# Layer 1 of a mixture-of-experts and attention block: one fused stage per group of batches, gates by tanh, and expert results weighted by ScalarE and added by GpSimd

## The chip, the core and the metric

The kernel runs on one core of a Trainium2 chip. Its time is in device microseconds (us) of that core, the median of several runs; lower is better. Engines: TensorE (PE; its weight loads PEld), VectorE (DVE), ScalarE (ACT), GpSimd (POOL) and SyncE (SP), which only issues DMAs. The granted clock of TensorE is 1.00 at 2.4 GHz and 0.50 at 1.2 GHz.

## The reference, cut to what matters

For x of 4 batches x 2048 rows x 256 columns, float32:

```python
x = x + 0.5 * ffn(layernorm(x))        # layer 0
x = x + attention(layernorm(x))
x = x + 0.5 * ffn(layernorm(x))        # layer 1

def ffn(x):                            # 16 experts of 128, top 2, and a shared expert of 256
    w, e = top2(x @ router_w.T + router_bias); w = softmax(w)
    routed = sum_k w[k] * ((silu(x @ gate[e[k]]) * (x @ up[e[k]])) @ down[e[k]])
    return routed + (silu(x @ sh_gate.T) * (x @ sh_up.T)) @ sh_down.T

def attention(x):                      # 16 heads of 16
    first, rest = x[:, :256], x[:, 256:]
    comp = mean_of_4_rows(relu(first @ W1 + b1) @ W2 + b2)        # 64 rows
    return concat(causal_self_attn(first), cross_attn(rest, comp))
```

## The kernel before, in words

Work goes by pairs of 128-row tiles (256 rows): 8 pairs a batch, 32 in all. `make_plan` writes the order of stages by hand, and each engine runs through them with its own instruction order, written out in one function per engine and stage. `fence` makes an engine wait at a stage's start until the others have ended the stage before.

- **T**, tokens of one batch: load a pair's rows, layer norm (`statistics`, `layer_norm` L1037 ff.: a chain of 17 small operations, each waiting for one before), turn them on TensorE, router logits, the shared expert's gate and up products in three float32r passes (`three`, L1446 to L1448), silu (L778), product (L994), down product (L1506), sum (L1001), store. While batch b runs, the routing of batch b-1 is worked out beside it: `route_slots` on VectorE, tables of places and pages by GpSimd (`build`, L729 and L731, 32 pairs of them), inverted by TensorE (`invert`, L1462), then `list_slots`.
- **E**, experts of one or two parts (a part is one or two or three batches): GpSimd gathers rows by list (L714), TensorE does gate, up and down, ScalarE stores results by slot.
- **A**, attention of one batch of layer 0's result: `ready` on VectorE (L1266, L1271) adds the two gathered and weighted expert results to the rows and takes statistics; layer norm for two pairs at a time; the first pair of a batch is the **self** pair (context keys and values, compressed keys and values, causal self-attention in 16 half-heads, L1677 ff.), the other seven are **cross** pairs (turn rows, queries, scores, maxima L1321, maxima turned L1435, scores turned less the maxima L1824 and L1725, exp L873, values L1842, sums, `norm` L1334 to L1342, output product L1668, `add` L1348, store). Scores use four banks of PSUM, 2 to 5. GpSimd gathers the expert results two pairs ahead (L647).
- **C**: the final sums of the last batch.

Order: T0 for four batches, E0, then for batches 0 to 2 A and T1 in turn, E1 of part 0 (batches 0 and 1), A and T1 of batch 3, E1 of parts 1 and 2, C. A stage may carry `last`: the final sums of finished batches, for each pair `last_pair` on GpSimd (store the sum of two before, wait for it, load the rows L672, four gathers L647) and `last_sum` on VectorE. The attention of batch 3 carries 16 such pairs, two a step.

## Time and profile before

| | us |
|---|---|
| median of 3 runs (2019.04 to 2025.05) | 2020.66 |
| the profiled execution's own time | 2017.39 |
| its span | 2015.7 |
| attention and token stages of batches 0 to 2 | 755.5 |
| attention of batch 3 with 16 final pairs, its tokens | 307.8 |

The two last lines run from TensorE's last matmul of one expert stage to its first of the next. How to read the rows: a timeline line has start, duration, engine, line, operation, out<-in, count and in brackets the idle time before it and who ended it; a group has count, busy us, mean ns of one, then the idle time before and its releasers. A line of the view by stretches has the stretch and its length, busy us and count for PE, PEld, DVE, ACT and POOL, then TensorE's granted clock, the DMA share and GB/s.

### The profile page before, as it was taken

How to read it: one execution, taken by the hardware profiler on the slowest of the kernel's cores; microseconds unless marked ns; L12 is line 12 of the kernel's file. 1: busy time of each engine (PE TensorE's matmuls, PEld its weight loads, DVE VectorE, ACT ScalarE, POOL GpSimd, SP SyncE). 2: the span in 40 equal slices, each digit the busy share in tenths (PEclk: the TensorE clock that was granted, in tenths of full speed). 3: DMA queues.
4: the chain of work that ended last, by engine and by line, in shares of the span. 5: the costliest groups of instructions: out<-in, count | busy, mean ns of one | idle time of the engine just before them, and what ended most of it. 6: DMA issues, size and time to landing. Idle time of an engine off the chain costs nothing.

```text
span 2015.7 us, 35866 instructions
## 1 busy us (share of the span) xinstructions
PE 1529.2 (76%) x11418; PEld 1302.9 (65%) x11419; DVE 1047.2 (52%) x3253; ACT 622.3 (31%) x1254; POOL 872.7 (43%) x1108
## 2 busy tenths in 40 slices
PE   4797788999967778777687777989786545799540
PEld 4787678999955557555575555879654435799530
DVE  4657547444453654546645466534446546474322
ACT  2333224444422323223222222244322112244210
POOL 4563486666621200210073100776433652866646
PEclk9898799999967779677796777999876667899775
...
GB/s 116 225 110 69 74 80 148 170 170 171 174 91 27 53 68 99 54 35 25 63 110 64 32 22 69 79 151 169 170 53 79 127 152 87 90 158 183 155 137 172
DMA packets 166003, 215.73 MB, mean 107 GB/s; under 512 B 18800, under 2 KB 143856, under 8 KB 165872
## 3 DMA queue, kind: packets, MB, share of 16 engines
...
## 4 chain that ended last, share of the span: by engine, by line
PE 59%; POOL 13%; DVE 13%; issue 7%; DMA 5%; ACT 4%; ACTq 0%; DVEq 0%; POOLq 0%; SPq 0%
PE bank L1446 8%; PE bank L1435 8%; PE bank L1447 7%; PE bank L1448 7%; PE bank L1585 7%; PE bank L1506 4%; DMA out<-normalised_rows 3%; PE bank L1768 2%; POOL normalised_rows L647 2%; POOL queries_high L731 2%; POOL gathered_last_results L647 2%; DVE score_maxima L1321 2%; PE bank L1824 2%; PE bank L1842 2%; POOL rows_and_results L714 2%
## 5 line engine op out<-in xcount | busy, mean ns | idle before, releaser
L714 POOL DMA_INDIRECT rows_and_results<-normalised_by_token,rows_of_slots x336 | 319.0, 949 | 183.1 <-PE bank L1435 106.5
L647 POOL DMA_INDIRECT gathered_results<-slot_results,slot x128 | 121.6, 950 | 419.5 <-DVE combined_rows L1271 280.7
L1219 DVE TENSOR_TENSOR rows_transposed_low<-bank,rows_transposed_high 128x512 fp32r<-128x512 f32 x168 | 115.9, 690 | 253.1 <-ACT rows_transposed_high L804 253.1
L1446 PE MATMUL bank<-expert_gate_up_high,rows_transposed_high 128*128 x672 | 206.4, 307 | 39.2 <-DVE rows_transposed_low L1219 38.4
L729 POOL TENSOR_SCALAR keys_high<-iota,place_in_page_of_choice 128x128 fp32r<-128x128 f32 x96 | 57.4, 598 | 344.6 <-DVE place_in_page_of_choice L1158 337.0
L1447 PE MATMUL bank<-expert_gate_up_low,rows_transposed_high 128*128 x672 | 191.0, 284 | 0.0
L1448 PE MATMUL bank<-expert_gate_up_high,rows_transposed_low 128*128 x672 | 190.8, 284 | 0.0
L1585 PE MATMUL bank<-expert_down,hidden_work 128*128 x672 | 179.4, 391 | 0.7
L1446 PE MATMUL bank<-rows_transposed_high,shared_gate_up_high 128*128 128x256 f32 x512 | 158.7, 310 | 0.3 <-DVE hidden_work L994 0.3
L1446 PEld LDWEIGHTS bank<-expert_gate_up_high,rows_transposed_high 128*128 128x128 f32 x672 | 129.8, 193 | 43.4 <-issue 42.7
L1447 PE MATMUL bank<-rows_transposed_low,shared_gate_up_high 128*128 128x256 f32 x512 | 152.3, 297 | 0.0
L1448 PE MATMUL bank<-rows_transposed_high,shared_gate_up_low 128*128 128x256 f32 x512 | 151.9, 297 | 0.0
L1435 PE MATMUL bank<-identity,hidden_work 128*128 128x128 f32 x464 | 95.8, 305 | 69.9 <-ACT hidden_work L758 57.7
L819 ACT ACTIVATE rows_and_results<-bank 128x512 f32<-128x512 f32 x168 | 100.4, 598 | 150.8 <-PE bank L1585 150.8
L804 ACT ACTIVATE rows_transposed_high<-bank 128x512 fp32r<-128x512 f32 x168 | 100.4, 598 | 142.8 <-ACT rows_and_results L819 97.7
L1447 PEld LDWEIGHTS bank<-expert_gate_up_low,rows_transposed_high 128*128 128x128 f32 x672 | 130.0, 193 | 0.0
L1448 PEld LDWEIGHTS bank<-expert_gate_up_high,rows_transposed_low 128*128 128x128 f32 x672 | 129.0, 192 | 0.0
L1585 PEld LDWEIGHTS bank<-expert_down,hidden_work 128*128 128x128 f32 x672 | 116.8, 194 | 18.5 <-issue 8.8
L1435 PE MATMUL bank<-identity,rows_and_results 128*128 128x128 f32 x672 | 105.3, 281 | 26.8 <-DMA rows_and_results<-normalised_by_token,rows_of_slots 26.8
L1506 PE MATMUL bank<-shared_down,hidden_work 128*128 128x256 f32 x512 | 121.1, 380 | 0.0
L758 ACT ACTIVATE normalised_rows<-rows_and_results,minus_mean_by_deviation,rstd 128x256 f32<-128x256 f32 x128 | 68.7, 592 | 163.8 <-DVE minus_mean_by_deviation L1074 156.1
L731 POOL TENSOR_SCALAR queries_high<-iota,page_of_choice,token_of_batch_plus_one 128x48 fp32r<-128x48 f32 (+2 forms) x192 | 115.3, 601 | 0.0
...
## 6 DMA issues: line engine op xcount, KB each, us to landing
...
```

Of the source, the lines that this page charges most:

```text
L647: gp.indirect_dma_start(into[:, t, k, :], None, ys[part], bass.IndirectOffsetOnAxis(ap=slot[:, b, k, 2 * i + t:2 * i + t + 1], axis=0))\
L714: gp.indirect_dma_start(rows[:, i % NS, t, :], None, norm_d, bass.IndirectOffsetOnAxis(ap=listed[:, page:page + 1], axis=0))\
L731: gp.tensor_scalar(page_one[n % BUILT][:, 0:width], iota_f[:, 0:width], pagef[:, k, t:t + 1], token_f[:, t:t + 1], ALU.is_equal, ALU.mult) ...
L804: act.activation(flat(xt_h[:, k]), bank[k][:], ACT.Copy)\
L819: act.activation(flat(outs[:, s]), bank[6 + s % 2][:], ACT.Copy)\
L1219: dve.tensor_tensor(flat(xt_l[:, k]), bank[k][:], flat(xt_h[:, k]).bitcast(F32), ALU.subtract)\
L1435: return pe.transpose(out_, in_, ident[:])
L1446: pe.matmul(out_, lh, rh, start=first, stop=False)
L1447: pe.matmul(out_, lh, rl, start=False, stop=False)
L1448: return pe.matmul(out_, ll, rh, start=False, stop=last)
L1506: m = pe.matmul(bank[6 + s % 2][:, t * D:(t + 1) * D], work[:, 1 + i % 2, h, t * P:(t + 1) * P], sd[:, h, :], start=h == 0, stop=h == SH / ...
L1585: m = pe.matmul(bank[6 + k][:, t * D:(t + 1) * D], ht[:, k, t * P:(t + 1) * P], ed[:, ds(e, 1), :].rearrange("p a d -> p (a d)"), start=Tr ...
```

## The change

The stages A and T1 of one batch become a stage **F** for a list of batches: (0, 1, 2) and (3). Its steps f run over all their pairs and four more; step f works on the attention of pair f and the tokens of pair f-3 (turned in the step of f-2), on all engines. The sums of attention are kept in SBUF as the tokens' input, instead of a store and a load. One layer-norm chain per step serves the row pair f+2 and the token pair f-2. Silu becomes (tanh(x/2) + 1) x, the product with up follows as a second operation, and the half is taken in the final factor, 0.25. The weighting of gathered results goes to ScalarE (`weigh`, four operations), the two additions to GpSimd (`combine`). Scores and self-attention use banks 2 and 3 in turns instead of 2 to 5, since 4 and 5 hold the gate and up products and the down product; the output product goes to bank 7. Scratch tiles lie in `ed`, the experts' down weights, which are loaded anew at the start of each E1 stage. The routing of the batches in F is worked out in eight steps each, in four of which GpSimd builds eight table pairs, TensorE inverts them and VectorE adds them to the list (first step of batch 0: f=11, of batch 1: f=19; of batch 2: f=0 of the second F). A final pair in F has one buffer for its gathered results.

The core of the diff (indentation taken out, parts of one function together; `maxima`, `scores` and `scores_turned` by halves of two banks are shown by their calls and by one wait):

```diff
-plan = [("T", 0, b, ()) for b in range(B)] + [("E", 0, (0, 1), ())]
-for b in range(B - 1):
-    plan += [("A", 0, b, ()), ("T", 1, b, ())]
-return plan + [("E", 1, (0,), ()), ("A", 0, B - 1, (0, 1)), ("T", 1, B - 1, ()), ("E", 1, (1, 2), (2,)),
-               ("C", 1, B - 1, ())]
+return [("T", 0, b, ()) for b in range(B)] + [("E", 0, (0, 1), ()), ("F", 1, (0, 1, 2), ()), ("E", 1, (0,), ()),
+                                              ("F", 1, (3,), (0, 1)), ("E", 1, (1, 2), (2,)), ("C", 1, B - 1, ())]
...
-last_gath = [xn[:, 2:4], sb("gathered_last_results", [P, 2, 2, D])]
-last_x = xn[:, 0:2]
+second_gath = sb("gathered_last_results", [P, 2, 2, D])
+last_x = xn[:, 2:4]
+def last_results(ph, s):
+    return second_gath if s and ph["kind"] == "E" else gath[:, 1]
...
+scratch = ed.rearrange("p e d -> p (e d)")
+xln = scratch[:, 0:4 * D].rearrange("p (k t d) -> p k t d", k=2, t=2)
+xt_f = scratch[:, 4 * D:6 * D].rearrange("p (c n) -> p c n", c=KC)
+xf = scratch[:, 6 * D:8 * D].rearrange("p (c n) -> p c n", c=KC)
...
+def fused(ph):
+    for f in range(-1, ph["pairs"] + 4):
+        if f + 5 < ph["pairs"]:
+            load_rows(ph, f + 5)
+        if 0 <= f - 2 < ph["pairs"]:
+            j = f - 2
+            sp.wait_ge(f_tokens.sem, f_tokens.done(ph["a"] + j))
+            sp.dma_start(norm_v[ph["b"][0] * PB + j], xn[:, j % 2]).then_inc(norm_stored[j % NS].sem, 16)
+        if f >= 4:
+            j = f - 4
+            sp.wait_ge(t_out.sem, t_out.done(ph["t"] + j))
+            sp.dma_start(acc_v[ph["b"][0] * PB + j], outs[:, j % NS]).then_inc(outs_stored[j % NS].sem, 16)
...
+elif ph["kind"] == "E" and phases[ph["n"] - 1]["kind"] == "F":
+    load_down(down_in)
...
+if ph["kind"] == "F":
+    gp.wait_ge(last_out.sem, last_out.done(l - 1))
...
+def gather(ph, f):
+    c, alternate = ph["c"] + f, not ph["last"] or f < 2
+    if f % PB == 0:
+        results_stored(0, ph["b"][f // PB])
+    if f >= 2:
+        gp.wait_ge(c_out.sem, c_out.done(c - (2 if alternate or f == 2 else 1)))
+    gather_pair(gath[:, f % 2 if alternate else 0], gathered[c % 2], 0, ph["b"][f // PB], f % PB)
+def combine(ph, f):
+    s, g = f % NS, ph["c"] + f
+    results = gath[:, f % 2 if not ph["last"] or f < 2 else 0]
+    gp.wait_ge(rows_in[s].sem, (f - s + ph["a"]) * (16 // NS) + 16)
+    gp.wait_ge(f_scaled.sem, f_scaled.done(ph["a"] + f))
+    if f >= NS:
+        gp.wait_ge(a_out.sem, a_out.done(ph["a"] + f - NS))
+    gp.tensor_tensor(rows[:, s], rows[:, s], results[:, :, 0, :], ALU.add).then_inc(c_out.sem, 2)
+    gp.wait_ge(c_out.sem, c_out.done(g, 2))
+    gp.tensor_tensor(xa(f), rows[:, s], results[:, :, 1, :], ALU.add).then_inc(c_out.sem, 2)
+def fused(ph):
+    ahead = 1 if ph["last"] else 2
+    gp.wait_ge(phase_done["act"].sem, ph["n"])
+    gp.wait_ge(phase_done["dve"].sem, ph["n"])
+    gather(ph, 0)
+    gather(ph, 1)
+    for f in range(3):
+        combine(ph, f)
+        if f + ahead > 1:
+            gather(ph, f + ahead)
+    lasts = 0
+    for f in range(ph["pairs"] + 4):
+        if f + 3 < ph["pairs"]:
+            combine(ph, f + 3)
+            if f + 3 + ahead < ph["pairs"]:
+                gather(ph, f + 3 + ahead)
+        if ph["last"] and LAST_OF_SLOT[f]:
+            last_pair(ph, lasts)
+            lasts += 1
+        r, c = fused_route(ph, f)
+        if r and c >= ROUTE_CHUNKS - 1:
+            gp.wait_ge(placed.sem, r["r"] + 1)
+            for n in range(BUILT * (c - ROUTE_CHUNKS + 1), BUILT * (c - ROUTE_CHUNKS + 2)):
+                build(r, n, fused_tables)
+        if ph["last"] and LAST_OF_SLOT[f] > 1:
+            last_pair(ph, lasts)
+            lasts += 1
...
+def weigh(f):
+    g, b, i = ph["c"] + f, ph["b"][f // PB], f % PB
+    results = gath[:, f % 2 if not ph["last"] or f < 2 else 0]
+    act.wait_ge(gathered[g % 2].sem, (g - g % 2) * 32 + 64)
+    for t in range(2):
+        for k in range(2):
+            act.activation(results[:, t, k, :], results[:, t, k, :], ACT.Copy,
+                           scale=wts[:, b, k, 2 * i + t:2 * i + t + 1]).then_inc(f_scaled.sem, 1)
...
+def tanh(j, h):
+    g = ph["t"] + j
+    act.wait_ge(gu_pe.sem, gu_pe.done(g, h + 1))
+    act.activation(th[:, h], bank[4 + h][:, 0:2 * P], ACT.Tanh, scale=0.5).then_inc(gu_tanh.sem, 1)
...
+for f in range(pairs + 4):
+    b = (ph["a"] + f) // PB
+    tokens_now = 0 <= f - 3 < pairs
+    cross = f < pairs and f % PB
+    if cross:
+        maxima(f)
+    if tokens_now:
+        tanh(f - 3, 0)
+    if cross:
+        exps(f, 0)
+        if f + 1 < pairs:
+            high(f + 1)
+        exps(f, 1)
+        if f + 1 < pairs:
+            queries_high(f + 1)
+    elif f < pairs:
+        context(b)
+        if tokens_now:
+            tanh(f - 3, 1)
+    if f + 3 < pairs:
+        weigh(f + 3)
+    if f + 2 < pairs:
+        apply_rows(f + 2)
+    if 0 <= f - 2 < pairs:
+        apply_tokens(f - 2)
+    if tokens_now and not (f < pairs and f % PB == 0):
+        tanh(f - 3, 1)
+    if 0 <= f - 2 < pairs:
+        token_high(f - 2)
+    if f < pairs and f % PB == 0:
+        compressed(b)
+        maxima(f)
+        self_exps(b)
+        high(f + 1)
+        queries_high(f + 1)
...
+def gated(j, h):
+    g = ph["t"] + j
+    dve.wait_ge(gu_tanh.sem, gu_tanh.done(g, h + 1))
+    dve.scalar_tensor_tensor(th[:, h], th[:, h], 1.0, bank[4 + h][:, 0:2 * P], ALU.add, ALU.mult)\
+        .then_inc(f_gate.sem, 1)
+    dve.wait_ge(f_gate.sem, f_gate.done(ph["a"] + j, h + 1))
+    dve.wait_ge(dn_pe.sem, dn_pe.freed(g, 2))
+    dve.tensor_tensor(work[:, 1 + j % 2, h], th[:, h], bank[4 + h][:, 2 * P:4 * P], ALU.mult)\
+        .then_inc(gu_hid.sem, 1)
...
+for f in range(pairs + 4):
+    rows_now, tokens_now, next_row = f < pairs, 0 <= f - 3 < pairs, f + 1 < pairs
+    cross = rows_now and f % PB
+    if 0 <= f - 1 < pairs:
+        norm(f - 1)
+    if 0 <= f - 4 < pairs:
+        sums(f - 4)
+    if tokens_now:
+        gated(f - 3, 0)
+    if 0 <= f - 2 < pairs:
+        token_statistics(f - 2)
+    if cross and next_row:
+        low(f + 1)
+    if 0 <= f - 1 < pairs:
+        add(f - 1)
+    if 0 <= f - 4 < pairs:
+        choose(f - 4)
+    if f + 2 < pairs:
+        row_statistics(f + 2)
+    if f + 2 < pairs or 0 <= f - 2 < pairs:
+        chain(f)
+    if ph["last"] and f and LAST_OF_SLOT[f - 1] > 1:
+        last_sum(ph, summed, summed % 2)
+        summed += 1
+    if cross:
+        if next_row:
+            queries_low(f + 1)
+        if next_row and (f + 1) % PB:
+            maxima(f + 1, 0)
+        if tokens_now:
+            gated(f - 3, 1)
+        if next_row and (f + 1) % PB:
+            maxima(f + 1, 1)
+        if tokens_now:
+            logits_of(f - 3)
+        if 0 <= f - 2 < pairs:
+            token_low(f - 2)
+    else:
+        if rows_now:
+            keys_low((ph["a"] + f) // PB)
+        if tokens_now:
+            gated(f - 3, 1)
+            logits_of(f - 3)
+        if 0 <= f - 2 < pairs:
+            token_low(f - 2)
+        if rows_now:
+            self_maxima(ph["a"] + f, (ph["a"] + f) // PB)
+            low(f + 1)
+            queries_low(f + 1)
+            maxima(f + 1, 0)
+            maxima(f + 1, 1)
+    if ph["last"] and LAST_OF_SLOT[f]:
+        last_sum(ph, summed, summed % 2)
+        summed += 1
+    if f >= PB + 3 and (f - PB - 3) % PB == 0:
+        r = ph["batches"][(f - PB - 3) // PB]
+        dve.wait_ge(chosen.sem, chosen.done(r["t"] + PB - 1, 3))
+        dve.tensor_tensor(wexp[:, 0, :], top[:, :, 1], top[:, :, 0], ALU.subtract).then_inc(route.sem, 1)
+    r, c = fused_route(ph, f)
+    if r:
+        if c == 0:
+            running[0] = route_slots(r, 1, fused_memory)
+        if c < ROUTE_CHUNKS:
+            next(running[0])
+        if c >= ROUTE_CHUNKS - 1:
+            list_slots(r, 1, c - ROUTE_CHUNKS + 1)
...
+for f in range(pairs + 4):
+    rows_now, tokens_now, a, b = f < pairs, 0 <= f - 3 < pairs, ph["a"] + f, (ph["a"] + f) // PB
+    next_row, turning = f + 1 < pairs, 0 <= f - 2 < pairs
+    next_cross = next_row and (f + 1) % PB
+    counted = ph["t"] + min(f - 4, pairs - 1) if f >= 4 else None
+    if rows_now and f % PB:
+        turn_maxima(ph, f)
+    if tokens_now:
+        gate_up(f - 3, 0)
+    if rows_now and f % PB == 0:
+        if f:
+            output(ph, f - 1)
+        context(ph, f)
+        if tokens_now:
+            gate_up(f - 3, 1)
+            misc_free(f)
+            logits_of(f - 3)
+        if turning:
+            token_turn(f - 2, f)
+        self_scores(a, b, 0)
+        compressed(b)
+        if tokens_now:
+            down_(f - 3)
+        self_scores(a, b, 1)
+        compressed_keys_values(b)
+        self_scores(a, b, 2)
+        self_scores_turned(ph, f, b)
+        rows_turned(ph, f + 1)
+        misc_free(f)
+        queries(ph, f + 1, ph["t"] + f - 3 if tokens_now else None)
+        scores(ph, f + 1, 0)
+        scores(ph, f + 1, 1)
+    else:
+        if rows_now:
+            scores_turned(ph, f, 0)
+        if next_row:
+            rows_turned(ph, f + 1)
+        if 0 <= f - 1 < pairs:
+            output(ph, f - 1)
+        if rows_now:
+            scores_turned(ph, f, 1)
+        misc_free(f)
+        if next_row:
+            queries(ph, f + 1, counted)
+        if rows_now:
+            values(ph, f)
+        if next_cross:
+            scores(ph, f + 1, 0)
+        if tokens_now:
+            gate_up(f - 3, 1)
+        if next_cross:
+            scores(ph, f + 1, 1)
+        if tokens_now:
+            if next_row:
+                pe.wait_ge(a_ql.sem, a_ql.done(a + 1))
+            logits_of(f - 3)
+        if turning:
+            token_turn(f - 2, f)
+        if tokens_now:
+            down_(f - 3)
+    r, c = fused_route(ph, f)
+    if r and (c == 1 or c >= ROUTE_CHUNKS - 1):
+        if next_row:
+            pe.wait_ge(a_ql.sem, a_ql.done(a + 1))
+        if tokens_now:
+            pe.wait_ge(logits_dve.sem, logits_dve.done(ph["t"] + f - 3))
+        if c == 1:
+            ranks(r, 1)
+        else:
+            n = BUILT * (c - ROUTE_CHUNKS + 1)
+            invert(r, n, n + BUILT, fused_tables, 1, c - ROUTE_CHUNKS + 1)
...
+if half == 0:
+    pe.wait_ge(a_ql.sem, a_ql.done(a))
+    if f % PB == 1:
+        pe.wait_ge(s_exp.sem, s_exp.done(b))
+    else:
+        pe.wait_ge(x_exp.sem, x_exp.done(x - 1))
 else:
-    pe.wait_ge(x_exp.sem, x_exp.done(a - b - 2))
+    pe.wait_ge(x_mx.sem, x_mx.done(x, 2))
 for t in range(2):
     for c in range(2):
-        for g in range(4):
-            m = pe.matmul(bank[2 + g][:, (2 * t + c) * P:(2 * t + c + 1) * P],
+        for g in (2 * half, 2 * half + 1):
+            m = pe.matmul(bank[2 + g % 2][:, (2 * t + c) * P:(2 * t + c + 1) * P],
...
+FUSED_LISTS = INVERSE // BUILT
+ROUTE_SLOTS = ROUTE_CHUNKS - 1 + FUSED_LISTS
+LAST_OF_SLOT = (2, 2, 2, 2, 1, 1, 1, 1, 2, 2, 0, 0)
```

## Rows read from the trace of the kernel before

**Rows 1.** The page: busy time by engine, and the chain that ended last.

```profile
PE 1529.2 (76%) x11418; PEld 1302.9 (65%) x11419; DVE 1047.2 (52%) x3253; ACT 622.3 (31%) x1254; POOL 872.7 (43%) x1108
...
PE 59%; POOL 13%; DVE 13%; issue 7%; DMA 5%; ACT 4%; ACTq 0%; DVEq 0%; POOLq 0%; SPq 0%
```

**Rows 2.** Busy us (count) of PE, PEld, DVE, ACT, POOL, PE clock, DMA, by stretch.

```profile
559.50:1315.00 755.50, 576.29 (x4595) 451.18 (x4595) 402.93 (x1236) 206.98 (x431) 160.36 (x220) 0.76 0.18 58
1443.70:1751.50 307.80, 192.62 (x1545) 151.84 (x1545) 163.97 (x495) 70.27 (x145) 148.32 (x188) 0.72 0.32 99
649.00:740.00 91.00, 73.19 (x612) 52.11 (x610) 51.67 (x117) 24.32 (x48) 11.35 (x12) 0.74 0.18 56
764.00:790.00 26.00, 26.00 (x200) 24.92 (x200) 12.39 (x51) 9.15 (x20) 0.00 (x0) 1.00 0.29 101
```

**Rows 3.** Timeline of TensorE: maxima turned, two pairs apart.

```profile
905.86 0.41 PE L1435 MATMUL bank<-identity,score_maxima 128*128 128x128 f32 x2 [1.40 <-DVE rows_and_results L1348]
...
936.42 0.41 PE L1435 MATMUL bank<-identity,score_maxima 128*128 128x128 f32 x2 [1.40 <-DVE rows_and_results L1348]
```

**Rows 4.** Timeline of VectorE: ends of one layer-norm chain.

```profile
905.63 0.15 DVE L1051 TENSOR_TENSOR mean_difference<-bn_stats 128x4 f32<-128x4 f32 x1
...
908.34 0.16 DVE L1074 SCALAR_TENSOR_TENSOR minus_mean_by_deviation<-mean,rstd 128x4 f32<-128x4 f32 x1
```

**Rows 5.** Groups of VectorE, shapes apart: count, busy us, mean ns, idle before.

```profile
L1321 DVE TENSOR_REDUCE score_maxima<-bank 128x8 f32<-128x512 f32 x112 | 69.5, 683 | 49.8 <-PE bank L1812 49.8
...
L994 DVE TENSOR_TENSOR hidden_work<-hidden_work,bank 128x256 f32<-128x256 f32 x128 | 51.9, 417 | 90.8 <-ACT hidden_work L778 90.7
...
L1334 DVE STREAM_TRANSPOSE hidden_work<-bank 128x512 f32<-128x512 f32 x32 | 22.6, 707 | 0.0
...
L1035 DVE BATCH_NORM_STATS2 bn_stats<-combined_rows 128x6 f32<-128x256 f32 x56 | 21.1, 418 | 1.0
...
L971 DVE TENSOR_REDUCE logits<-bank 128x32 f32<-128x64 f32 x64 | 13.8, 216 | 0.4
```

**Rows 6.** Timeline of GpSimd: two gathers in a row.

```profile
1094.20 0.94 POOL L647 DMA_INDIRECT gathered_results<-slot_results,slot  x1 [22.29 <-DVE combined_rows L1271]
1095.45 0.95 POOL L647 DMA_INDIRECT gathered_results<-slot_results,slot  x1 [0.30 <-issue]
```

**Rows 7.** Groups of GpSimd.

```profile
L729 POOL TENSOR_SCALAR keys_low<-iota,place_in_page_of_choice 128x128 fp32r<-128x128 f32 x96 | 57.4, 598 | 4.2 <-PE bank L1462 4.1
...
L731 POOL TENSOR_SCALAR queries_high<-iota,page_of_choice,token_of_batch_plus_one 128x48 fp32r<-128x48 f32 x96 | 50.9, 530 | 0.0
...
L636 POOL TENSOR_TENSOR expert_gate_up_low<-raw_weights,expert_gate_up_high 128x512 fp32r<-128x512 f32 x16 | 20.4, 1278 | 1.3
```

**Rows 8.** Timeline of TensorE: a self step's ends, an attention stage's first work.

```profile
1071.44 1.91 PE L1677 MATMUL bank<-raw_weights,wk 128*128 128x256 f32 x4
...
1128.93 0.60 PE L1435 MATMUL bank<-identity,score_maxima 128*128 128x128 f32 x2 [2.63 <-DVE score_maxima L1321]
...
1452.17 1.09 PE L1435 MATMUL bank<-identity,hidden_work 128*128 128x128 f32 x4 [8.45 <-ACT hidden_work L758]
```

**Rows 9.** Timeline of GpSimd: two final pairs' loads.

```profile
1583.72 0.74 POOL L672 DMA_DIRECT2D normalised_rows<-partial_sums  x1 [2.26 <-DMA out<-normalised_rows]
...
1592.61 0.74 POOL L672 DMA_DIRECT2D normalised_rows<-partial_sums  x1 [2.25 <-DMA out<-normalised_rows]
```

**Rows 10.** DMA issues: the load of the down weights.

```profile
expert_down<-in_L_ffn_down_proj SPq DMA_DIRECT2D x1, 2048.0 KB, 11.2
```

**Rows 11.** Groups of ScalarE: table loads before the routing's exp.

```profile
L793 ACT ACT_TABLE_LOAD x8 | 10.3, 1283 | 0.8
```

**Rows 12.** Timeline of the start: the first layer-norm chain, and GpSimd beside it.

```profile
17.32 0.67 DVE L1051 TENSOR_TENSOR mean_difference<-bn_stats 128x4 f32<-128x4 f32 x1
...
24.52 0.16 DVE L1074 SCALAR_TENSOR_TENSOR minus_mean_by_deviation<-mean,rstd 128x4 f32<-128x4 f32 x1
...
18.62 1.26 POOL L636 TENSOR_TENSOR shared_gate_up_low<-raw_weights,shared_gate_up_high 128x512 fp32r<-128x512 f32 x1
```

696 lines of the change are left out of this document (388 added, 308 removed).

## The prediction

> **What bounds it now.** I read the page's totals and its chain first [rows 1]: TensorE is busy 76% of the span and heads the chain with 59%, so no engine is full over the kernel. Busy time and clock by stage [rows 2] show where the slack is. The change touches two stretches alone: 559.5 to 1315.0 us (attention and token stages of batches 0 to 2, 755.5 us) and 1443.7 to 1751.5 us (batch 3, with the final sums of batches 0 and 1, 307.8 us), 1063.3 us in all. In them VectorE is busy 403 and 164 us, ScalarE 207 and 70, GpSimd 160 and 148, TensorE 576 and 193 at a granted clock of 0.76 and 0.72. In attention pairs (649 to 740 us) the clock is 0.74 and TensorE is held by a round trip in each step; in token pairs (764 to 790 us) it is 26.0 of 26 us busy at 1.00, the 2.4 GHz level.
>
> **Work of one pair.** Two cross-attention pairs take 30.6 us, 15.3 each: maxima are turned at 905.86 and, two pairs later, at 936.42 [rows 3], and one of the two holds a layer-norm chain. TensorE's part at 1.00 is about 73.2 x 0.74 / 5.95 pairs = 9.1 us. A token pair has 44 matmul records, 200 of them in 26 us, so 5.7 us at 1.00 (6.3 with slot inversions). Together 14.8 us of TensorE, where now 15.3 + 6.3 = 21.6 us pass.
>
> **VectorE in a fused step** (in its queue's order): layer-norm chain 905.63 to 908.42, 2.8 us [rows 4], now once per pair for row and token together instead of once per two; normalising the heads 2.6 (L1334 and three more of 128x512 or less [rows 5]); five more of 128x512 at 0.61 each, 3.05; four maxima of 683 ns, 2.45 with overlap; the gate now takes two operations per half, four of 417 ns and their waits, 1.85; two pairs of statistics of 418 ns, 1.5; logits and top two, eight of at most 216 ns, 1.0. Sum 15.2 us. The combination (four of 0.44 us) has left for ScalarE and GpSimd. I add the waits that this order leaves: queries_low must follow the chain, scores need it (0.5), only two score banks make maxima and scores take turns (0.6), the second gate half waits for matmul and tanh (0.7). That is 17.0 us at 1.00; for moments at the lower clock I take 17.5 us. ScalarE has about 10.6 us in it (207 us over 24 pairs now, and four weighings of 0.5). The bounds: 15.2 (VectorE without a wait) and 20.5 (below).
>
> **GpSimd** has 4 gathers at 1.25 us (0.95 and 0.30 of issue [rows 6]), 5.0 us, and two sums of 128x512 at 1.28 us (L636 [rows 7]), 2.55: 7.6 us, hidden. But its queue is in order. combine(f+3) waits for ScalarE's weighting, which stands behind both exps and queries_high of step f, so it can start about 10.2 us into the step (at 1.00: maxima turned and first gate half 1.9, scores 1.0, rows turned 0.5, output 1.6, scores 1.0, exps 1.2, queries' high part 1.0, weighing 2.0; my estimate from the matmul rows' spacing of 0.11 to 0.21 us). In four steps of each routed batch eight table pairs stand behind it: 8 x (0.60 + 0.53), overlapping by 0.04 a time, = 8.7 us (L729 and L731 [rows 7]), and TensorE's inversion and VectorE's list end the step with them: 10.2 + 2.55 + 5.0 + 8.7 + 1.7 = 28.2, taken as 28.5 us. That hits f = 15, 17, 18; f = 16 is a self step that covers it, and from f = 21 nothing is left to combine.
>
> **Self steps.** Now 1071.44 to 1128.93, 57.5 us, from the context's first matmul to the next pair's maxima [rows 8]. The chain inside it leaves (-2.7). Two banks for four cost one exp round trip in five of eight half waves (5 x 1.3 = +6.5) and +1.0 in the next pair's maxima: 62 us for the first. Where tokens run beside it the queue in front (norm, gate, sums, chain, three ScalarE pieces) puts the first maxima some 8 us later: 70 us. Bounds: 57.5, if all fills gaps, and 82, if the 5.7 us of TensorE and 7 us of VectorE come on top.
>
> **Sum, first fused phase** (24 pairs and 4 drain steps). Its start: gathers now wait for the end of the expert phase, two pairs are fetched and weighed before the first is added, so the 8.45 us gap [rows 8] becomes 18.5, and 5.8 to the context, 24.3. Then f=0: 62; f=1, 2 without token work 32; 16 plain cross steps x 17.5 = 280; three at 28.5 = 85.5; two self steps 140; drain 33 + 5; routing pieces at step ends (35 small operations a batch, now on VectorE's full queue) 20; end gap 8. Sum 690, against 755.5: **-65**. What pays is the 21.6 to 17.5 and three token stages' ramps; what takes back is self steps, routing and start.
>
> **Sum, second fused phase.** Each final pair costs GpSimd 8.9 us, 1583.72 to 1592.61 [rows 9]: a store, its landing (2.3), a load, four gathers. Now two of them and a gather make a 23 us step. Fused, with the same 2 in a step, but one after combine and gather and waited for at the step's end by VectorE: 10.2 + 2.55 + 5.0 + 9.0 + 2.5 landing + 1.75 sum = 31 us, three times (93). f=4 has one and the tables, 32; f=5 to 7 one and the tables, 9.0 + 8.7 + 1.8 = 19.5 each (58); f=0 hides its two, 62; drain steps 13 + 22.5 + 14 + 6; start 24.3; routing 8; end gap 8. Sum 341, against 307.8: **+33**. So here what was covered becomes the step.
>
> **Other edits.** The down weights are overwritten by scratch and reloaded twice: 11.2 us to landing [rows 10], issued as the expert phase begins, needed some 19 us later in its first down matmul. Hidden; bound 0 to +5 each, 0 taken. Tanh for silu: eight of ScalarE's table loads sit before the exp of the routing [rows 11] at 1.28 us, now mostly gone, all off the path, 0.
> Total -65 + 33 = -32 us from the profiled 2017.4 us: **1985 us**. The median shown is 3.3 us above that execution, which I leave inside the range.
>
> **Rivals.**
> *GpSimd's queue doesn't hold the step.* If ScalarE weighs earlier (exps are early when TensorE runs at 1.00 throughout), the three long steps and the four of the second phase fall by 8 each and cross steps go to 16.0, self steps to 62: -56 - 24 - 16 on top, 1889; with half of that, 1937. For it: ScalarE is busy 27% of both stretches [rows 2]. Against: it is in order behind the scores. Chance 0.22.
> *Slower: the clock.* Place: the cross steps. The attention stretch, TensorE busy 80%, has 0.74 [rows 2], since it idles in each step; only the stretch without idle time has 1.00. Fused, 14.8 of 17.5 us are busy, with one idle of over 2 us while the chain delays queries_low. At 0.74 TensorE needs 14.8/0.74 = 20.0 us, and the step is about 20.5: 24 cross steps with token work x 3.0 = +72, 2057. It decides from 1.3 us more per step on (32/24). For me the filled step is nearer to the token stretch. Chance 0.2.
> *Slower: GpSimd in VectorE's way.* At the kernel's start the same chain took 17.32 to 24.60, 7.3 us for 2.8, while GpSimd worked on 128x512 tiles of 1.26 us [rows 4, 12]. If GpSimd's two sums met the chain in each step, it would wait up to 2.5 us: 24 x 2.5 = +60, 2045. By my timing the sums start as the chain ends (10.2 against 10.6 us), so they meet rarely; the tables meet it in f=23 to 26 and at the end of the second phase. Chance 0.09.
> The Trainium skill, SBUF — State Buffer, section "SBUF: two separate sides", says that a VectorE operation with two SBUF inputs and a GpSimd operation that reads SBUF exclude each other for a whole instruction. By that rule the new sums on GpSimd, and not just the table building, can stop the chain [rows 12], and the trace agrees there.
> *Tanh and exp in different tables.* Then each cross step has two loads of 1.28 us [rows 11], up to 24 x 2.6 = +62, 2047. Chance 0.03.
> The Trainium skill, ScalarE: Activation LUTs, section "Table sets: the hidden batching unit", has tanh in exp's set. By it this term is zero; the trace before, which has no tanh, can't show it.
> *Nothing comes of it.* The gain in cross steps is eaten by looser coupling of four engines, a microsecond a step: 2011. Chance 0.06; the forecast's own case has 0.4.
>
> **Numbers.** Forecast 1985. Its own case spans 1950 to 2010; the range goes to the halfway fast rival and to the clock case: 1900 to 2060. No change is within 0.3% (6 us), about what a measurement of this kernel can tell. Faster: 0.22 + 0.36 of 0.4 + 0.02 = 0.60; same 0.10; slower 0.30.
>
> **What would show it.** Right: cross steps of 17 to 18 us with VectorE over 85% busy; steps near 28 us where table building ends the wait; 30 us steps with the final pairs; self steps near 70; clock near 0.95 in cross steps; first phase about 690 us, second about 340. Wrong: a second phase below 300 us (then GpSimd's order is not what I think), a clock of 0.75 in cross steps, chains of 5 us or more in most steps, table loads by the hundred, or a wait of TensorE for the down weights.

## The result, and the profile after

The changed kernel takes 2089.5 us against 2020.6 us before, medians of ten runs each: ratio 1.034, 95% interval 1.032 to 1.037, 69 us slower. I had forecast 1985 us, 32 us faster. The profiled execution has a span of 2078.4 us against 2015.7 us.

The page's totals and its chain, after (columns as in [rows 1]):

```profile
PE 1591.0 (77%) x11418; PEld 1346.0 (65%) x11419; DVE 1064.1 (51%) x3420; ACT 666.1 (32%) x1374; POOL 955.3 (46%) x1172
...
PE 55%; DVE 17%; POOL 14%; issue 6%; ACT 4%; DMA 3%; ACTq 0%; POOLq 0%; DVEq 0%
```

No engine is full after either, and TensorE's busy time grew by 62 us with the same number of matmuls. A self step, whose rows stand further down, has more busy time at a lower granted clock than before. Busy time by stretch, after: the first fused phase, the second, and three cross steps (against [rows 2]):

```profile
560.97:1321.91 760.94, 604.85 (x4594) 470.25 (x4595) 402.13 (x1325) 239.76 (x521) 229.84 (x276) 0.78 0.14 42
1452.06:1813.54 361.48, 224.09 (x1544) 173.54 (x1545) 182.33 (x573) 81.65 (x175) 176.49 (x212) 0.70 0.25 75
718.40:768.50 50.10, 47.31 (x452) 39.43 (x452) 42.91 (x139) 25.86 (x54) 19.86 (x20) 1.00 0.27 82
```

The first phase took 760.9 us where the stages it replaces took 755.5; the second 361.5 against 307.8. That is +5.4 and +53.7, and nearly all of the 62.7 us by which the span grew. The third row shows that the idea works where it meets plain cross steps: 16.7 us for the attention of one pair and the tokens of another, at clock 1.00, which is 2.4 GHz, where 21.6 us passed before. Not every cross step runs like that (more of it below), but the larger loss lies elsewhere.

The timeline of TensorE, after: three maxima turns of plain steps, a self step (f=8) from its context's first matmul to the maxima of the next pair, another (f=16) likewise, and two steps that build tables (f=17, 18):

```profile
751.78 0.39 PE L1693 MATMUL bank<-identity,score_maxima 128*128 128x128 f32 x2
...
768.48 0.38 PE L1693 MATMUL bank<-identity,score_maxima 128*128 128x128 f32 x2
...
790.36 0.89 PE L2044 MATMUL bank<-expert_down,wk 128*128 128x256 f32 x3 [1.00 <-DVE rows_and_results L1530]
...
875.74 0.47 PE L1693 MATMUL bank<-identity,score_maxima 128*128 128x128 f32 x1 [1.45 <-DVE score_maxima L1503]
...
1030.39 0.89 PE L2044 MATMUL bank<-expert_down,wk 128*128 128x256 f32 x3 [0.87 <-DVE rows_and_results L1530]
...
1119.77 0.69 PE L1693 MATMUL bank<-identity,score_maxima 128*128 128x128 f32 x2
...
1149.08 0.69 PE L1693 MATMUL bank<-identity,score_maxima 128*128 128x128 f32 x2
...
1180.98 0.69 PE L1693 MATMUL bank<-identity,score_maxima 128*128 128x128 f32 x2
```

A plain step is 768.48 - 751.78 = 16.7 us. Table steps are 29.3 and 31.9 (forecast 28.5). Self steps are 875.74 - 790.36 = 85.4 and 1119.77 - 1030.39 = 89.4 us, where I had 70. So that was the suspect, and within it the banks: the view by line of what ScalarE's 64 self-attention exps (four batches) waited for, and who waited for them. Before:

```profile
  PE bank L1787: 44.0, 12
  PE bank L1773: 27.8, 20
...
  PEld bank L1785: 2.8, 8
```

After:

```profile
  PE bank L2159: 69.0, 12
  PE bank L2145: 49.8, 20
...
  PEld bank L2140: 25.7, 34
  PE bank L2140: 15.2, 28
```

Before, TensorE hardly waited for an exp (2.8 us). After, the score matmuls (L2140) wait 41 us for exps to clear one of the two banks, and the exps wait 119 us for scores instead of 72. The same view of VectorE's 48 maxima of the self part shows that TensorE waits for these too, 38.5 us after:

```profile
  PEld bank L2111: 20.7, 14
  PE bank L2111: 17.8, 14
```

### The profile page after: what moved, and what is told of

The parts are those of the page before. It is cut to its first block, busy times and chain, and to the rows that moved or that the text cites. A ratio compares the mean times of both kernels' runs of the same rounds, so it can differ in the third digit from the quotient of the medians.

```text
span 2078.4 us, 36248 instructions
## 1 busy us (share of the span) xinstructions
PE 1591.0 (77%) x11418; PEld 1346.0 (65%) x11419; DVE 1064.1 (51%) x3420; ACT 666.1 (32%) x1374; POOL 955.3 (46%) x1172
## 3 DMA queue, kind: packets, MB, share of 16 engines
q0 software_dynamic: 32256, 90.22, 16.7%
## 4 chain that ended last, share of the span: by engine, by line
PE 55%; DVE 17%; POOL 14%; issue 6%; ACT 4%; DMA 3%; ACTq 0%; POOLq 0%; DVEq 0%
PE bank L1693 7%; PE bank L1847 7%; PE bank L1704 6%; PE bank L1705 6%; PE bank L1706 6%; POOL gathered_results L694 3%; PE bank L2140 3%; PE bank L2030 3%; PE bank L1928 2%; PE bank L1766 2%; POOL queries_high L822 2%; PE bank L2157 2%; DMA out<-normalised_rows 1%; POOL expert_gate_up_high L786 1%; PE bank L2188 1%
## 5 line engine op out<-in xcount | busy, mean ns | idle before, releaser
L743 POOL TENSOR_TENSOR rows_and_results<-rows_and_results,gathered_results 128x512 f32<-128x512 f32 x32 | 41.1, 1285 | 471.5 <-ACT gathered_results L943 471.4
L694 POOL DMA_INDIRECT gathered_results<-slot_results,slot x208 | 199.9, 961 | 102.6 <-issue 54.4
L1380 DVE TENSOR_TENSOR rows_transposed_low<-bank,rows_transposed_high 128x512 fp32r<-128x512 f32 x168 | 115.9, 690 | 249.5 <-ACT rows_transposed_high L895 249.3
L1704 PE MATMUL bank<-rows_transposed_high,shared_gate_up_high 128*128 128x256 f32 x512 | 166.5, 325 | 4.2 <-DVE rows_and_results L1595 4.1
L1693 PE MATMUL bank<-identity,rows_and_results 128*128 128x128 f32 x672 | 106.3, 282 | 26.1 <-DMA rows_and_results<-normalised_by_token,rows_of_slots 24.3
L2030 PE MATMUL bank<-wo,expert_down 128*128 128x256 f32 x256 | 77.9, 459 | 59.9 <-DVE expert_down L1524 59.9
L1482 DVE TENSOR_TENSOR rows_transposed_low<-bank,rows_transposed_high 128x512 fp32r<-128x512 f32 x32 | 21.9, 684 | 185.4 <-ACT rows_transposed_high L980 181.5
L1704 PEld LDWEIGHTS bank<-rows_transposed_high,shared_gate_up_high 128*128 128x128 f32 x512 | 110.2, 215 | 8.4 <-issue 6.2
L1693 PEld LDWEIGHTS bank<-identity,rows_and_results 128*128 128x128 f32 x672 | 84.3, 145 | 42.9 <-issue 13.7
```

What stands on the lines that cost most here:

```text
L694: gp.indirect_dma_start(into[:, t, k, :], None, ys[part], bass.IndirectOffsetOnAxis(ap=slot[:, b, k, 2 * i + t:2 * i + t + 1], axis=0))\
L1380: dve.tensor_tensor(flat(xt_l[:, k]), bank[k][:], flat(xt_h[:, k]).bitcast(F32), ALU.subtract)\
L1693: return pe.transpose(out_, in_, ident[:])
L1704: pe.matmul(out_, lh, rh, start=first, stop=False)
L2030: m = pe.matmul(bank[7][:, t * D:(t + 1) * D], xt_f[:, k, t * P:(t + 1) * P], wo_s[:, k, :], start=k == 0, stop=k == KC - 1)
```

## The experiments

Theory A is the two score banks, B the clock and the mere presence of token work in the self step, C the second phase and the table steps. "Gain" is the difference of ratios to the kernel before, times 2020.6 us.

**1. Four banks in the self part of the changed kernel** (banks 4 and 0 are idle there once the gate is read and the tokens' rows are split). All score matmuls and the maxima of the self part take their bank in the same way, and the waits for exps change like those for maxima:

```
- act.activation(pt[:, n % 4, 0:3 * P], bank[2 + n % 2][:, 0:3 * P], ACT.Exp, ...)
+ act.activation(pt[:, n % 4, 0:3 * P], bank[(2, 3, 4, 0)[n % 4]][:, 0:3 * P], ACT.Exp, ...)
- pe.matmul(bank[2 + g % 2][...
+ pe.matmul(bank[(2, 3, 4, 0)[g]][...
- if 4 * w + g >= 2: pe.wait_ge(s_mx.sem, s_mx.done(b, 4 * w + g - 1))
+ if w: pe.wait_ge(s_mx.sem, s_mx.done(b, 4 * w + g - 3))
+ if w == 0 and half and f:
+     pe.wait_ge(gu_hid.sem, gu_hid.done(ph["t"] + f - 3, 1))
+     pe.wait_ge(tr_low.sem, tr_low.done(ph["t"] + f - 2))
```

> The changed kernel, with the self-attention scores of a batch's first pair (maxima and exps) put into four banks in turn (2, 3, 4, 0) as in the kernel before, instead of two (2, 3). Theory A (two banks: TensorE writes a group's scores, then waits until the engine that reads the bank is done, every two groups): each of the four self steps loses what it was over my forecast, about 20 us, and the whole comes to 2089.5 - 80 = about 2010 us (1995 to 2035); in the trace the exps of a wave come every 6 to 7 us instead of every 10. Theory B (the self step is long because TensorE's clock was at its lower level in it and because the token work of other pairs is put into the same step, whatever the banks): 2075 to 2090 us. Theory C (the time lost is elsewhere, in the second fused phase with its final pairs, and in steps that build tables): no more than 15 us of gain, 2075 or more.

Measured: 2010.7 us, ratio 0.994 (0.992 to 0.996), 81 us below the changed kernel. The same view by line, of this kernel:

```profile
  PE bank L2163: 42.4, 12
  PE bank L2149: 28.5, 20
...
  PEld bank L2161: 2.8, 8
```

The waits for and of the exps are those of before within 2 us, and TensorE's wait for the self part's maxima is down to this:

```profile
  PEld bank L2115: 0.3, 1
```

One edit turns the change from 3.4% slower into 0.6% faster; B and C fall as the main cause. The edit moves the maxima and the exps together, so how the loss divides between the two was not tested.

**2. The converse: two banks in the kernel before**, with the changed kernel's self_scores and self_scores_turned and nothing else:

```
- pt[:, n % 4, 0:3 * P], bank[2 + n % 4][:, 0:3 * P], ACT.Exp
+ pt[:, n % 4, 0:3 * P], bank[2 + n % 2][:, 0:3 * P], ACT.Exp
- pe.wait_ge(s_exp.sem, s_exp.done(b, 4 * w - 3 + g))
+ pe.wait_ge(s_exp.sem, s_exp.done(b, 4 * w + g - 1))
```

> The kernel before, with nothing changed but that the self-attention scores go to two banks (2, 3) in turn instead of four, with the waits of the changed kernel. Theory A: the four self parts get some 20 us longer each, 2020.6 + 80 = about 2100 us (2085 to 2115), which is more than the whole loss of the change. Theory B: 2020 to 2030 us, the banks alone do nothing. Theory C: 2020 to 2035 us.

Measured: 2105.6 us, ratio 1.041 (1.039 to 1.043): +82 us, 20.6 us for each self step, with no fused work anywhere.

```profile
  PE bank L1788: 69.1, 12
  PE bank L1774: 54.3, 20
...
  PEld bank L1769: 25.1, 30
  PE bank L1769: 15.1, 28
```

The same waits as in the changed kernel appear. The two runs settle it from both sides: -81 and +82 us.

The Trainium skill, Perfetto Trace Analysis, section "Matmuls", says that independent groups should rotate through different PSUM banks, so that the emptying of one overlaps the next. The runs agree, and add how far the number matters: two banks in rotation still left TensorE 41 us of waiting in which four left 2.8 (waits for exps).

**3. Tables first.** In GpSimd's loop the table building moved ahead of the sum:

```
  for f in range(ph["pairs"] + 4):
+     r, c = fused_route(ph, f)
+     if r and c >= ROUTE_CHUNKS - 1:
+         gp.wait_ge(placed.sem, r["r"] + 1)
+         for n in range(BUILT * (c - ROUTE_CHUNKS + 1), BUILT * (c - ROUTE_CHUNKS + 2)):
+             build(r, n, fused_tables)
      if f + 3 < ph["pairs"]:
          combine(ph, f + 3)
...
-     if r and c >= ROUTE_CHUNKS - 1:
...
```

> The changed kernel, where GpSimd builds a step's tables before it sums the expert results of the pair three steps on, and no longer after (its sum waits for ScalarE's weighing, which ScalarE does late in its step). Theory D (table steps are long by the wait of the tables behind the weighing, while TensorE stands at the product with them): steps 15 to 18 of the first fused phase lose their excess over a plain step, 15 + 4 + 12 + 15 us, steps 4 and 5 of the second some 12 + 8 us: 2089.5 - 55 to 66, about 2030 us (2015 to 2050). Rival (GpSimd itself is full in these steps, so the order of its queue moves nothing, and the sum that now comes late holds VectorE's statistics up): 2080 to 2095 us. Theory A says nothing here.

Measured: 2044.5 us, ratio 1.011 (1.008 to 1.013), 48 us off. The place of the wait in the changed kernel, end of step 15, on GpSimd and TensorE:

```profile
1006.51 1.27 POOL L743 TENSOR_TENSOR rows_and_results<-rows_and_results,gathered_results 128x512 f32<-128x512 f32 x1 [11.43 <-ACT gathered_results L943]
...
1014.22 0.63 POOL L820 TENSOR_SCALAR places_of_choices<-iota,place_in_page_of_choice 128x128 fp32r<-128x128 f32 x1
```

```profile
1009.48 1.99 PE L1928 MATMUL bank<-shared_down,hidden_work 128*128 128x256 f32 x8 [0.52 <-DVE hidden_work L1583]
1015.51 0.38 PE L1722 MATMUL bank<-gathered_last_results,places_of_choices 128*128 128x48 f32 x1 [4.04 <-POOL gathered_last_results L822]
...
1023.01 0.41 PE L1722 MATMUL bank<-gathered_last_results,places_of_choices 128*128 128x48 f32 x1 [0.68 <-POOL gathered_last_results L822]
```

GpSimd stands 11.43 us for ScalarE's weighing, sums, gathers, and only then builds tables that it could have built in most of that time (in run 3, below, the first of them waits 1.62 us for VectorE); TensorE walks through eight inversions at the pace of the building. With the tables first, the same queue in run 3:

```profile
999.50 0.62 POOL L820 TENSOR_SCALAR places_of_choices<-iota,place_in_page_of_choice 128x128 fp32r<-128x128 f32 x1 [1.62 <-DVE place_in_page_of_choice L1314]
...
1011.40 1.27 POOL L743 TENSOR_TENSOR rows_and_results<-rows_and_results,gathered_results 128x512 f32<-128x512 f32 x1 [3.08 <-ACT gathered_results L943]
```

The building lies in the wait, and steps 17 and 18 fall from 29.3 and 31.9 to 19.5 and 23.1 us.

**4. SiLU instead of tanh** in the fused phases:

```
- act.activation(th[:, h], bank[4 + h][:, 0:2 * P], ACT.Tanh, scale=0.5)
+ act.activation(th[:, h], bank[4 + h][:, 0:2 * P], ACT.Silu)
- dve.scalar_tensor_tensor(th[:, h], th[:, h], 1.0, bank[4 + h][:, 0:2 * P], ALU.add, ALU.mult)
- ... bank[5][:], 0.25, ...
+ ... bank[5][:], 0.5, ...
```

> The changed kernel with the gate of the fused phases by SiLU of ScalarE as in the kernel before (one VectorE operation of 0.5 us less for each half of the hidden columns, output scale 0.5 for 0.25). If SiLU and exp need different tables of ScalarE (theory), each of 32 steps reloads tables two to four times at 1.28 us, on the way from scores to exps: 2089.5 + 40 to + 130, 2130 to 2220 us. If they don't (rival), it saves two short VectorE operations a step and nothing is lost: 2070 to 2090 us.

Measured: 2088.7 us, ratio 1.031 (1.028 to 1.034), no different from the changed kernel (the two intervals overlap). Yet the tables are switched, as the groups of ScalarE in this kernel say:

```profile
L975 ACT ACT_TABLE_LOAD x30 | 38.5, 1283 | 0.5
L1006 ACT ACT_TABLE_LOAD x24 | 30.8, 1283 | 0.4
```

Both my theory (they cost 40 us or more) and its rival (there are none) were off: 54 loads, 69 us of ScalarE, in these two lines, and the time stays, inside the range that the rival gave for another reason. What made them good can only be argued: the VectorE operation on the same path that goes. In the profiled execution the cross steps f=4 to 6 took 20.3 us each (clock 0.83), against 16.7 in the changed kernel, and f=12 and 13 took 17.6 and 18.8 (1.00) against 22.6 and 23.7; so the sum came out nearly even. The changed kernel has no load at L975 or L1006, so tanh and exp do share a set here. The Trainium skill, ScalarE: Activation LUTs, section "Table sets: the hidden batching unit", says so too.

**5. Both repairs**, 1 and 3, together:

> The changed kernel with both repairs at once: four banks for the self-attention scores (as in the first run) and the tables built ahead of the sums on GpSimd (as in the third). If the two losses lie in different parts of the steps they add up: 2010.7 - (2089.5 - 2044.5 = 45) = about 1966 us (1955 to 1985), 2.8% below the kernel before. If they share the same stall (the self step of pair 16 has both), 1985 or more.

Measured: 1969.9 us, ratio 0.975 (0.972 to 0.978). 120 us off the changed kernel, where the two alone give 81 + 48: they add up but for 9 us.

**6. No final pairs in the second fused phase** (this kernel leaves out the output of batches 0 and 1, and so the whole work of sixteen final pairs, not only their place in the steps):

```
- ("F", 1, (3,), (0, 1))
+ ("F", 1, (3,), ())
```

> The changed kernel, where the second fused phase does none of the sixteen final pairs (the plan's entry names no last batches; the output of batches 0 and 1 is left out). Theory E (GpSimd, with 9 us for a final pair beside sums, gathers and tables, sets steps 2 to 5 of that phase: 38.5, 34.1, 47.4 and 25.8 us against 16.7 of a plain cross step): about 50 us less, 2040 us (2025 to 2055). Rival (the final pairs lie in time that is there anyway, the steps are long by the waits of VectorE and ScalarE on each other): 2075 to 2090 us. By my forecast's terms (62 + 93 + 32 + 58 us, against 62 and seven steps of 17.5 to 28.5) it would be 60 to 90 us less.

Measured: 2002.6 us, ratio 0.991 (0.990 to 0.993), 88 us off; more than the 35 to 65 us that I expected of it, and within the 60 to 90 us of the forecast's own terms. Steps 2, 3 and 4 fall from 38.5, 34.1 and 47.4 to 19.5, 17.5 and 24.0 us. The groups of GpSimd in the changed kernel, from 1560.4 to 1744.1 us, say what it does there:

```profile
L694 POOL DMA_INDIRECT gathered_results<-slot_results,slot x52 | 50.6, 973 | 16.5 <-issue 15.7 <-POOL combined_rows L745 0.8
...
L723 POOL DMA_DIRECT2D normalised_rows<-partial_sums x10 | 7.4, 735 | 87.7 <-DVE normalised_rows L1427 75.4 <-DMA out<-normalised_rows 12.3
L743 POOL TENSOR_TENSOR rows_and_results<-rows_and_results,gathered_results 128x512 f32<-128x512 f32 x4 | 5.5, 1377 | 30.9 <-ACT gathered_results L943 30.9
```

Of 184 us it stands 75 for VectorE's sum of the final pair before (one buffer for both). The loop closes on VectorE and TensorE; this is TensorE in step 2:

```profile
1602.45 2.93 PE L2030 MATMUL bank<-wo,expert_down 128*128 128x256 f32 x6 [18.41 <-DVE expert_down L1524]
```

VectorE at that time:

```profile
1595.75 0.88 DVE L1422 SCALAR_TENSOR_TENSOR normalised_rows<-gathered_results,weights,normalised_rows 128x256 f32<-128x256 f32 x2 [15.16 <-DMA gathered_results<-slot_results,slot]
```

VectorE waits 15.16 us at the step's end for the gathers of a final pair, with the next step's normalisation queued behind, and TensorE waits 18.41 us for that.

**7. The third part undone:** weighting and sums back on VectorE (`add_results` of the final sums, four operations a pair, after `chain(f)`), no `weigh`, no sums on GpSimd.

> The changed kernel with its third part undone: in the fused phases the expert results are weighted and added by four VectorE operations of 0.7 us a pair, as before; ScalarE's four weighings and GpSimd's two sums are gone. If VectorE's sum of 15.2 us and its chain set the cross step, it grows to 18 us and more: 22 plain steps of 16.7 get 1.3 to 2.8 us longer, + 30 to 60; the tables no longer wait for ScalarE's weighing, - 45 (as in the third run): 2075 to 2105 us. If TensorE's work of a step sets it (rival), the four operations fit into VectorE's slack and only the gain of the tables stays: 2035 to 2055 us.

Measured: 2108.6 us, ratio 1.045 (1.042 to 1.048), 22 us slower than the changed kernel, just above the range. **12. The same in run 5's kernel**, where the tables no longer wait:

> The fifth run's kernel (both repairs) with weighting and sums of the expert results back on VectorE, as in the seventh. If the seventh run's 2108.6 us held two things, the tables freed from ScalarE's weighing (-45, as in the third) and the cross steps longer by VectorE's four operations and the clock they cost (+64), then here only the second is left, since the tables are already ahead: 1969.9 + 64 = about 2034 us (2015 to 2050). If the seventh run's loss came instead from the table steps and self steps, 1975 to 1990 us.

Measured: 2008.4 us, ratio 0.991 (0.988 to 0.994), +32 us on run 5: below the range of 2015 to 2050 us and above the other case's 1990. So ScalarE's and GpSimd's share of the sums is worth 32 us net, half of what I had put on it. That run 7 also held 45 us of freed tables is not shown: with the tables already ahead the loss is 32 us and not 64, only 10 more than run 7's 22, and in run 7 the steps 17 and 18 fell from 29.3 and 31.9 to 27.9 and 27.5 us, not to run 3's 19.5 and 23.1. One step in the window view, run 12's (f=4 to 5), and two of the changed kernel (735.1 to 768.5 us):

```profile
713.80:735.30 21.50, 18.97 (x152) 15.97 (x152) 17.18 (x53) 7.09 (x14) 3.79 (x4) 0.84 0.21 64
```

```profile
735.10:768.50 33.40, 31.53 (x302) 26.29 (x302) 28.62 (x93) 17.24 (x36) 12.73 (x13) 1.00 0.26 81
```

VectorE has 17.18 us of work a step instead of 14.31, 2.9 more; but the step grows by 4.8, with the clock at 0.84 instead of 1.00. TensorE before the next pair's scores, run 12 and the changed kernel:

```profile
726.20 0.66 PE L2185 MATMUL bank<-compressed_keys_high,queries_high 32*128 32x128 f32 x8 [2.53 <-DVE queries_low L1477]
```

```profile
745.91 0.66 PE L2188 MATMUL bank<-compressed_keys_high,queries_high 32*128 32x128 f32 x8 [0.93 <-DVE queries_low L1489]
```

**8. One fused phase for all four batches**, and the experts of layer 1 in one phase of 88 pairs with 24 final pairs in it (the loop of final sums by batch, `begin` moved forward):

```
- ("F", 1, (0, 1, 2), ()), ("E", 1, (0,), ()), ("F", 1, (3,), (0, 1)), ("E", 1, (1, 2), (2,))
+ ("F", 1, (0, 1, 2, 3), ()), ("E", 1, (0, 1, 2), (0, 1, 2))
```

> Both repairs, and one fused phase for all four batches; then all experts of layer 1 in one phase of 88 pairs, with the 24 final pairs of batches 0 to 2 at one for every two pairs. The second start (21 + 5 us), the first drain (some 50 us) and the final pairs' share in fused steps (some 50 us) go; a final pair costs an expert phase 10.8 - 2 x 3.26 = 4.3 us, 16 of them 69 us: 1966 - 26 - 50 - 50 + 69 = about 1910 us (1890 to 1945). If the final pairs cost the expert phase more than that, because GpSimd's gathers of rows queue behind waits for results just stored, 1950 to 1990 us.

Measured: 1978.4 us, ratio 0.980 (0.978 to 0.981); no better than run 5. The rival held, though by another wait than it named; GpSimd's loads from 1640 to 1840 us, among the experts:

```profile
L723 POOL DMA_DIRECT2D normalised_rows<-partial_sums x14 | 10.5, 747 | 38.3 <-DMA out<-normalised_rows 38.3
```

Fourteen final pairs pass in 200 us, 14 us each, of which 2.7 are a load that waits for the store issued just before it.

**9 and 10. Gathers ahead of the load**, in run 5's and in run 8's kernel:

```
+ gather_pair(last_results(ph, n % 2), last_in[n % 2], 1, last["b"], n % PB)
  gp.wait_ge(sums_stored[n % 2].sem, 8 * (l - n % 2))
  gp.dma_start(last_x[:, n % 2], acc_v[...]).then_inc(sums_in[n % 2].sem, 16)
- gather_pair(last_results(ph, n % 2), last_in[n % 2], 1, last["b"], n % PB)
```

> The fifth run's kernel (both repairs), and in a final pair GpSimd issues the four gathers of the results ahead of the load of the pair's partial sums, not after it. The load waits for the store of the pair two before, issued just ahead: 2.2 to 5.2 us of GpSimd's time standing, in which the gathers can now be issued. Theory F (GpSimd's queue sets the pace of final pairs wherever they lie): 24 pairs by 2.2 us or more, 1970 - 40 = about 1930 us (1915 to 1950). Rival (in the fused phase the pair before must first be summed by VectorE, and that wait takes over what the gathers gain, so only the eight pairs of the expert phase gain): 8 x 2.5 = 20 us, about 1950 us.

> The eighth run's kernel (one fused phase, 24 final pairs among the experts) with the same exchange of gathers and load. In that phase two slot pairs and a final pair took GpSimd 13.8 us, of it 2.2 to 5.2 us standing for the store; TensorE alone needs 6.5. Theory F: 24 x 2.2 to 4 us less, 1978 - 53 to 96, about 1905 us (1880 to 1930). Rival (the transfers themselves set the pace, with DMA at 0.5 of the engines): 1960 or more.

Measured: run 9 1948.0 us, ratio 0.964 (0.961 to 0.967), 22 us off run 5, as its rival said: in the fused phase the wait only moves ahead of the gathers (GpSimd's group in run 9, 1460 to 1600 us):

```profile
L694 POOL DMA_INDIRECT gathered_results<-slot_results,slot x44 | 42.9, 975 | 65.9 <-DVE normalised_rows L1427 54.1 <-issue 11.0 <-POOL combined_rows L745 0.8
```

Run 10: 1924.1 us, ratio 0.954 (0.951 to 0.956), 53 us off run 8. The load's wait is gone (1640 to 1840 us again), and 17 to 18 pairs pass where 14 did:

```profile
L724 POOL DMA_DIRECT2D normalised_rows<-partial_sums x17 | 13.1, 770 | 0.8 <-DMA out<-normalised_rows 0.6 <-issue 0.2
```

This is the best kernel of the study, 94 us faster than before and 163 us faster than the change.

**11. The same exchange in the kernel before:**

> The kernel before with the exchange of gathers and load in its final pairs and nothing else, so that the repaired kernels stand against an old kernel with the same gain. Theory F: 24 final pairs by 2.3 us of standing for the store; 16 of them lie in the last attention stage, where GpSimd's 8.9 us a pair set the pace (rows of the forecast), 8 among the experts: 2020 - 55 = about 1965 us (1955 to 1985). If other waits take it over, 2000 to 2015 us. The part of the gain that comes from the fused phases themselves is what lies between this and the fifth and ninth run's kernels.

Measured: 1980.5 us, ratio 0.980 (0.978 to 0.982), 40 us. Against this old kernel run 9's, with the same exchange, is 1.6% faster and run 10's 2.7%: that part is due to the fused phases once they are repaired and, in run 10, to having one of them with the final sums among the experts.

## Why the prediction was wrong, by its own steps

| term | forecast us | measured us |
|---|---|---|
| start gap and what follows, to the context | 24.3 and 24.3 | 26.0 and 27.2 |
| plain cross step | 17.5 | 16.7 (f=4, 5, 6, 10, 11), up to 23.7 |
| 15 cross steps (f=3 to 7, 9 to 14, 19 to 22) and the routing in them | 282.5 | 278 |
| self step f=0 (first, second phase) | 62, 62 | 80.4, 81.2 |
| self steps f=8, f=16 | 70, 70 | 85.4, 89.4 |
| table steps f=15, 17, 18 | 28.5 each | 29.7, 29.3, 31.9 |
| end of a plain step's work to the self step's context (f=8, f=16) | none | 4.7, 7.1 |
| second phase, f=1 to 3 | 31 each, 93 | 20.2, 38.5, 34.1: 92.9 |
| second phase, f=4 | 32 | 47.4 |
| first phase, second phase | 690, 341 | 760.9, 361.5 |

**The step that failed is the self step's bank term.** I had seen the two banks and priced them at "one exp round trip in five of eight half waves (5 x 1.3 = +6.5) and +1.0": 7.5 us a self step. Runs 1 and 2 give 20.2 and 20.6 us. Three things were missing. Twelve groups of self maxima take turns in the two banks too, with VectorE, and TensorE waits 38.5 us for them in the four self steps, against 0.3 in run 1; I had counted only the next pair's. The exp's release is not 1.3 us of delay to one matmul group: the score matmuls wait 41 us for exps, 10 a self step, in the changed kernel, and in f=8 a wave of exps came every 10.4 us, against 4.8 in run 1. And TensorE's clock is lower in the two-bank step. These rows are f=16 from its own maxima to the next pair's, in the kernel before, the changed one and run 1:

```profile
1092.50:1128.93 36.43, 30.37 (x322) 20.96 (x323) 10.90 (x36) 8.55 (x19) 7.55 (x8) 0.78 0.11 30
```

```profile
1066.55:1119.77 53.22, 44.43 (x330) 30.71 (x331) 3.96 (x6) 8.55 (x19) 0.00 (x0) 0.56 0.00 1
```

```profile
1026.49:1064.02 37.53, 32.17 (x330) 22.59 (x331) 4.01 (x8) 8.56 (x19) 0.00 (x0) 0.77 0.01 1
```

The clock was 0.56 in the changed kernel, mostly the 1.2 GHz level, and the same 330 matmuls kept TensorE busy 44 us instead of 32. With the waits gone the clock is back at 0.77.

The four self steps exceed the forecast by 18.4 + 19.2 + 15.4 + 19.4 = 72 us of the 93 between the profiled span and 1985. In run 1 they took 65.5, 61.6, 69.4 and 66.7 us, 73 less. Their sum, 263 us, is nearly the forecast's 264, but the forecast had 30 us for the two banks in it. So the banks were mis-sized by 43 us, and the other 29 lie in something that four banks don't change. Part of it is before the scores: from the context to the self pair's own maxima the first self step took 26.4 us in run 1 against 20.7 in the kernel before, without any token work. The rest was not taken apart.

**What else was not in the sum.** Between the end of a step's own work and the context of the self step that follows, TensorE has the gate products and an output product of other pairs, 4.7 us before f=8 and 7.1 before f=16. Of the first phase's 71 us over the forecast the self steps are 53, these heads 12 and the table steps 5. The wait for tables at the end of step 15 was priced (28.5 us, measured 29.7), and it stands in front of the self step: the last inversion is at 1023.01 us, where the step's other work was done by 1011.5. That self step 16 would cover its own tables held, as GpSimd has no work in its second half (POOL 0.00 in the row above).

**Right:** the fast cross step (its 15.2 us of VectorE work came out at 14.3), the table steps, and the start gap. The final pairs in steps 2 and 3 of the second phase end with VectorE's wait for their gathers, as forecast, but that steps 1 to 3 sum to 92.9 us for 93 is partly luck, as step 1 took 20.2 us and not 31. The second phase was forecast 33 us longer than the stages it replaces and came out 54 longer; 19 of the 21 between are its self step. Step 4 was 15 us over and steps 5 and 6 together 4 (25.8 and 17.6); step 7 and the drain, 69.4 us until the experts' first work against 91 of forecast, made that good. Two ends of a chain were read 0.08 us early (by the rows they are 908.50 and 24.68 us); nothing hangs on it.

**The rivals.** The clock rival, with a chance of 0.2, happened in part. Most cross steps of the first phase ran at or near 1.00, but f=9, 12, 13 and 19 ran at 0.78 to 0.80 and took 21.1, 22.6, 23.7 and 20.4 us; here are f=9 and f=12:

```profile
875.74:896.84 21.10, 20.18 (x151) 16.74 (x151) 14.51 (x47) 8.67 (x18) 4.86 (x5) 0.78 0.14 45
930.22:952.85 22.63, 20.79 (x153) 17.15 (x153) 15.67 (x55) 8.85 (x19) 8.20 (x8) 0.79 0.26 76
```

The rival had worked out 20.5 us a step. Steps 12 and 13 have the routing's work on VectorE besides; step 9 has the same work as a step of 16.7 us and comes right after a self step at 0.64. Together the four are 21 us over 16.7 each, about what the forecast gave the routing (20), so the sum does not show it. The price showed up again when VectorE had 2.9 us more a step (run 12: 21.5 us). GpSimd in VectorE's way was seen, rarely. In the changed kernel the sums on GpSimd and VectorE's second half of a final sum meet once like this:

```profile
1679.47 1.54 POOL L743 TENSOR_TENSOR rows_and_results<-rows_and_results,gathered_results 128x512 f32<-128x512 f32 x1 [7.84 <-ACT gathered_results L943]
1681.16 1.26 POOL L745 TENSOR_TENSOR combined_rows<-rows_and_results,gathered_results 128x512 f32<-128x512 f32 x1
```

```profile
1679.01 0.88 DVE L1422 SCALAR_TENSOR_TENSOR normalised_rows<-gathered_results,weights,normalised_rows 128x256 f32<-128x256 f32 x2
1679.81 2.89 DVE L1427 SCALAR_TENSOR_TENSOR normalised_rows<-gathered_results,weights,normalised_rows 128x256 f32<-128x256 f32 x2
```

Two operations of one form took 0.88 us together, and the next two 2.89, beside GpSimd's sum. The Trainium skill, SBUF — State Buffer, section "SBUF: two separate sides", would have it so, since it lets a VectorE operation with two SBUF inputs and a GpSimd operation that reads SBUF exclude each other. But of the 40 layer-norm chains of the two phases 37 took at most 3.3 us (median 2.9) and three 5.0 to 5.2. The rival with 0.22 was that GpSimd's queue would not hold the step. It did hold it (11.43 us for the weighing), and run 3 shows the remedy I had not thought of, which is not an earlier ScalarE but another order on GpSimd. The error of judgment was to give no case to a self step far beyond its bound: I wrote 82 us as the upper bound, and two steps passed it (85.4 and 89.4). The range's top of 2060 came from the clock rival alone, with the self steps still at 62 and 70.
